# Feed-forward of a decoder layer: row normalisation moved to ScalarE, the down projection's wait split

## The diff under test

The normalised row is formed as x * rstd + shift by ScalarE, instead of (x - mean) * rstd by VectorE. POOL forms the shift, -mean * rstd, in two more steps after rstd. On ScalarE the operation stands at the end of the body. VectorE's operations keep their order otherwise. TensorE turns y between the two halves of h, and the down projection waits for h's first half before its first matmul, and for the second half before its ninth.

```diff
 # POOL
+            nc.gpsimd.memset(minus_one[:], -1.0).then_inc(minus_one_ready, 1)
+            pool.wait_ge(minus_one_ready, 1)
...
                 nc.gpsimd.tensor_tensor(rstd[p][:], r0, u, ALU.mult).then_inc(rstd_ready, 1)
+                pool.wait_ge(rstd_ready, i)
+                if not (isinstance(i, int) and i == 1):
+                    pool.wait_ge(y_ready, i - 1)
+                nc.gpsimd.tensor_tensor(shift[:], mean_var[p][:, 0:1], rstd[p][:], ALU.mult).then_inc(shift_step, 1)
+                pool.wait_ge(shift_step, 2 * i - 1)
+                nc.gpsimd.tensor_tensor(shift[:], shift[:], minus_one[:], ALU.mult).then_inc(shift_step, 1)
...
 # ScalarE
+            def normalise(i, p):
+
+                act.wait_ge(shift_step, 2 * i)
+                act.wait_ge(y_rounded, i)
+                nc.scalar.activation(y[:], x_in[p][:], ACT.Identity, bias=shift[:], scale=rstd[p][:]).then_inc(y_ready, 1)
...
                 if here:
                     silu(i, p, 3)
+                if ahead2:
+                    normalise(i + 2, p)
...
 # VectorE
-            def normalise(i, p):
-                dve.wait_ge(rstd_ready, i)
-                dve.wait_ge(y_rounded, i)
-                nc.vector.tensor_scalar(y[:], x_in[p][:], mean_var[p][:, 0:1], rstd[p][:], ALU.subtract,
-                                        ALU.mult).then_inc(y_ready, 1)
...
-
-                if ahead2:
-                    normalise(i + 2, p)
                 if here:
                     largest_h(i)
...
 # TensorE
-                pe.wait_ge(h_t_ready, 2 * i + 2)
                 for k in range(FC):
+                    if k % 8 == 0:
+                        pe.wait_ge(h_t_ready, 2 * i + k // 8 + 1)
                     last = mm(down_psum[:], h_t[:, k, :], down_w[:, k, :], start=(k == 0), stop=(k == FC - 1))
...
                 if before:
                     turn_h(i - 1, 0)
+                if ahead:
+                    turn_y(i + 1)
+                if before:
                     turn_h(i - 1, 1)
-                if ahead:
-                    turn_y(i + 1)
                 if here:
                     gate_up(i, p, 3)
```

More of the change, by code:

```diff
@@ L1468, in feed_forward @@
         y_q = sb("y_q", [P, D], I8)
+        shift = sb("shift", [P, 1])
+        minus_one = sb("minus_one", [P, 1])
         y_max = sb("y_max", [P, 1])
@@ L1500, in feed_forward @@
         rstd_ready = sem("rstd_ready")
+        minus_one_ready = sem("minus_one_ready")
+        shift_step = sem("shift_step")
         y_ready = sem("y_ready")
@@ L1858, in body @@
                     turn_h(i - 1, 0)
-                    turn_h(i - 1, 1)
                 if ahead:
                     turn_y(i + 1)
+                if before:
+                    turn_h(i - 1, 1)
                 if here:
```

## The program it belongs to

```python
x = x + attention(layernorm(x))
x = x + cross_attention(layernorm(x), ctx)
x = x + ffn(layernorm(x))              # the change is here

def layernorm(x): return (x - mean(x)) / sqrt(var(x) + 1e-5)
def act_quant(x):                      # per row
    scale = 127.0 / clip(max(abs(x)), 1e-5)
    return clip(round(x * scale), -128, 127) / scale
def ffn(x):                            # w_* are ternary after weight_quant
    gate = silu(act_quant(x) @ w_gate.T)
    up = act_quant(x) @ w_up.T
    return act_quant(gate * up) @ w_down.T
```

## Where the time went without the edit

| | |
|---|---|
| time, median of 3 runs | 1458.66 us (1457.28 to 1461.01) |
| profiled execution: its time, its span | 1457.89 us, 1456.1 us |
| TensorE matmuls busy | 1384.2 us, 95% |
| VectorE busy | 977.8 us, 67% |
| ScalarE busy | 808.8 us, 56% |
| POOL busy | 499.5 us, 34% |
| mean granted TensorE clock, share of full speed | 0.979 |

### One profiled run, no edit

How to read it: one execution, slowest core, us unless ns; L and a number is a source line. 1 busy time by engine, 2 the same in 40 slices (tenths; PEclk the granted TensorE clock), 3 DMA queues, 4 the chain that set the end, 5 groups by cost and what they waited for, 6 DMA issues and landing times. The chain is left out here.

```text
span 1456.1 us, 29418 instructions
## 1 busy us (share of the span) xinstructions
PE 1384.2 (95%) x10002; PEld 1095.5 (75%) x10042; DVE 977.8 (67%) x1953; ACT 808.8 (56%) x2099; POOL 499.5 (34%) x802
## 2 busy tenths in 40 slices
PE   6899999999999998959999999999995999999998
PEld 5788888888888886559999999999994444444443
DVE  4555556565566654348767776777664899999995
ACT  3566666666666666434344434443441666666665
POOL 4777777777777775200000000000000111111110
PEclk9899999999999999979999999999998999999999
DMA  6656766666666667176755665556534411122211
GB/s 205 162 150 162 179 171 168 160 167 167 167 167 167 163 173 202 50 207 196 225 198 178 197 211 186 176 194 213 177 101 134 161 67 65 65 71 80 65 65 44
DMA packets 110376, 220.43 MB, mean 151 GB/s; under 512 B 12832, under 2 KB 44048, under 8 KB 110320
## 3 DMA queue, kind: packets, MB, share of 16 engines
q1 hardware_dynamic: 110320, 219.70, 52.9%
HBM read 132.61 MB, written 28.31 MB: 111 GB/s over the span
## 5 line engine op out<-in xcount | busy, mean ns | idle before, releaser
L375 ACT ACTIVATE sa_probs<-sa_scores,sa_neg_max 112x224 f32<-112x224 f32 x256 | 118.8, 464 | 121.6 <-DVE sa_neg_max L500 121.6
L290 POOL TENSOR_TENSOR sa_probs<-sa_probs,sa_rsums 112x896 f32<-112x896 f32 x64 | 107.6, 1681 | 110.3 <-DVE sa_rsums L505 110.3
L43 POOL TENSOR_TENSOR rs_tmp<-mean_var,newton 112x2 f32<-112x2 f32 x32 | 6.3, 196 | 389.8 <-DVE mean_var L1218 384.2
L509 DVE COPY sa_probs_t<-sa_turned 112x336 f32<-112x336 f32 x128 | 64.2, 502 | 110.2 <-PE sa_turned L692 110.2
L1623 ACT ACTIVATE ff_gate<-ff_gate_psum,ff_scale_gate 128x512 f32<-128x512 f32 x112 | 74.4, 688 | 99.4 <-PE ff_gate_psum L1822 92.1
L1822 PE MATMUL ff_gate_psum<-ff_gate_w,ff_y_t 128*128 128x512 bf16 x421 | 110.9, 383 | 6.2 <-DMA ff_up_w<-w_ternary 4.8
L1828 PE MATMUL ff_up_psum<-ff_up_w,ff_y_t 128*128 128x512 bf16 x448 | 115.9, 381 | 0.0
L43 POOL TENSOR_TENSOR tile_tmp<-tile_mean_var,tile_newton 128x1 f32<-128x1 f32 x28 | 5.3, 189 | 316.2 <-DVE tile_mean_var L1668 257.6
L692 PE MATMUL sa_turned<-identity,sa_probs 112*112 112x112 f32 x768 | 97.4, 263 | 10.8 <-ACT sa_probs_t L384 8.2
L1344 PE MATMUL ca_bank<-ca_pt_hi,ca_ctx_hi 125*128 125x224 f32 x384 | 106.2, 276 | 1.5 <-DVE ca_pt_lo L1263 1.5
L1848 PE MATMUL ff_down_psum<-ff_down_w,ff_h_t 128*128 128x512 bf16 x435 | 102.0, 383 | 4.7 <-ACT ff_h_t L1633 2.0
(11 more groups left out here) (184 smaller groups left out, 4350.3 us busy)
## 6 DMA issues: line engine op xcount, KB each, us to landing
sa_stacked<-sa_parts SPq DMA_DIRECT2D x512, 112.0 KB, 2.3
ca_ctx_t_raw<-in_context_t SPq DMA_DIRECT2D x32, 750.0 KB, 8.1
ca_ctx_raw<-in_context SPq DMA_DIRECT2D x32, 750.0 KB
sa_w_raw<-in_w_pieces SPq DMA_DIRECT2D x16, 768.0 KB, 5.2
ca_w_piece<-in_w_pieces SPq DMA_DIRECT2D x16, 768.0 KB, 5.0
x_in<-in_x SPq DMA_DIRECT2D x16, 448.0 KB, 4.0
sa_x_res<-in_x SPq DMA_DIRECT2D x16, 448.0 KB, 4.7
x<-sa_x_out SPq DMA_DIRECT2D x16, 448.0 KB, 5.7
```

What stands on the lines that cost most here:

```text
L290: nc.gpsimd.tensor_tensor(probs[gp][:, :, 0:2 * T], probs[gp][:, :, 0:2 * T], late, ALU.mult)
L375: nc.scalar.activation(probs[gp][:, h, 0:2 * T], scores[0:T, h, 0:2 * T], ACT.Exp, bias=neg_max[gp][:, G + h:G + h + 1], accum_out=sums[gp ...
L509: nc.vector.tensor_copy(probs_t[gp][:, h, :], turned[1][0:T, 0:3 * T]).then_inc(turned_dve, 1)
```

## On the chip

Run time went up by 0.89%.

The changed kernel takes 1471.49 us (median of 4 runs, 1469.55 to 1472.37) against 1457.97 us of the kernel before beside it: 1.0089 of the time, 95% interval 1.0071 to 1.0107. It is 13.5 us slower. The profiled execution took 1471.36 us, with a span of 1469.5 us.

What follows compares the result with a forecast made beforehand. VectorE's loop was to bound the tile at 11.35 - 0.81 + 0.78, about 11.3 us; gains of some 0.05 us in each of about 26 tiles, 1.3 us, and about 1 us at the end gave 1456.2 us, between 1450.5 and 1461.5.

Steps and rivals of the forecast that it cites:

- most likely no change: Whole kernel: time within 0.3% of the kernel before, chance 0.49; faster by over 0.3% had 0.34, slower 0.17.
- The added delay: Feed-forward, inverse deviation to y's maximum: two more POOL steps, about 0.5 us, and ScalarE's longer pass, 0.25 us.
- The step that failed: VectorE's feed-forward loop: 0.75 to 0.8 us later, about its slack, so about 11.3 us a tile, with TensorE waiting.
- The two slacks: VectorE's steady waits in the feed-forward, for h's rounding 0.44 and the up product 0.37 us a tile; about 0.8 together.
- The prediction's 11.3 us: VectorE's loop per feed-forward tile after the change: 11.35 - 0.81 + 0.78, about 11.3 us.
- The rival named: Hand-offs POOL to ScalarE to VectorE cost 0.3 us more a tile: loop 11.6, time about 1464 us; slower had 0.17.
- TensorE alone: Feed-forward: with a wait per half of h and y's transposes between, TensorE would need about 0.4 us less a tile.
- The end: Last down projection: it starts on h's first half, which wins about 1 us.

## Review

### Why the prediction was wrong

The prediction was 1456.2 us with a range of 1450.5 to 1461.5, most likely no change; measured were 1471.5, 0.9% slower.

**The main cause.** Moving the normalisation to ScalarE lengthened the way from the row statistics to the residual by 0.8 us. SyncE issued the load of the next rows behind the output's store, which waits for the residual. So the later residual made the load later, the load made the statistics later, and the statistics the next residual. With the normalisation on VectorE and TensorE's part of the change alone, this ring was 11.26 us a tile; the 0.8 us came on top in full, and it was 12.07, where TensorE had set 11.35. With that load alone issued ahead of the store, the changed kernel took 1453.8 us in place of 1471.5, and 11.33 us a tile; the same edit in the kernel before changed nothing (1457.2 us against 1457.0). In whole kernels, both with TensorE's part of the change: moving the normalisation cost 21.5 us with the load behind the store (1450.0 to 1471.5) and 7.7 with it ahead (1446.1 to 1453.8). The change lost less than 21.5 because TensorE's part by itself gains 7.0.

**The added delay was sized rightly.** I had counted two more POOL steps, 0.5 us, and 0.25 us more for ScalarE's pass, together 0.75 to 0.8 us. From the start of the inverse deviation's last step to the start of y's maximum it was 0.81 us before (1306.15 to 1306.96) and 1.61 after (1315.96 to 1317.57): 0.80 us more, of which the two POOL steps are 0.54 (1315.96 to 1316.50).

**The step that failed** was "VectorE comes 0.75 to 0.8 us later, about what its slack was. Its loop then takes 11.35 - 0.81 + 0.78, about 11.3 us". It took the time VectorE waits as free for its whole loop, and put the load of the next rows at nothing, without a reason. The slack was read from VectorE's two waits for other engines, for h's rounding and for the up product, 0.44 and 0.37 us a tile, and both lie between the residual and the next statistics. Beside that stretch, from the same residual to the same statistics, runs a second path: store, load, load, landing. That path had next to no slack: in the kernel before the load landed only 0.02 to 0.33 us ahead of the statistics, 0.15 in the mean. It was in no list of steady waits, since almost nothing waited for it yet (0.1 us in all). The two slacks were used up as foreseen (11.0 us of waits for h's rounding became 0.2), but they could not shorten the other path, and VectorE waited 0.66 us a tile for the load instead.

The prediction's 11.3 us was right for the ring that it did see, from VectorE over POOL and ScalarE back to VectorE: with the load out of the way the tile took 11.33 us. And that ring is what keeps the move from being free: with the same early load and TensorE's part of the change, but the normalisation left on VectorE, the tile took 10.99 us and the kernel 1446.1.

**The rival named** was hand-offs from POOL to ScalarE to VectorE dearer by 0.3 us a tile, with 1464 us. It had the right sign and the wrong mechanism: the hand-offs cost what was forecast.

**TensorE's part** is the split wait of the down projection and y turned between h's halves. The estimate that TensorE alone would need about 0.4 us less a tile was near: 11.35 to 10.99 is 0.36, once neither the load nor ScalarE's hand-off held it. Alone, with the load still behind the store, this part brought 1450.0 us, and it too ended in waits for the load, at 11.26 us a tile.

**The end** was forecast as about 1 us won and was more. From the last statistics to the end of the span the three kernels without the split wait took 40.3 to 40.6 us, the four with it 37.2 to 38.5, so some 2 us less. The changed kernel is the 37.2; it owes 1.6 us to a higher TensorE clock in its last down projection, as told at the end.

**The order of issue.** SyncE's queue waited for the residual before the store, and the loads that stood behind it waited along:

```profile
SPq L1577 <- DVE ff_x_out L1754: 270.1, 26, 15.7
```

This is the only wait listed for that queue in the changed kernel, 270.1 us in 26 waits; the load's own condition, that its buffer be free, doesn't appear. The Trainium skill, on the page "DMA: Bandwidth & Descriptors", section "Anatomy of one DMA — SWDGE (gpsimd) path", says that a wait for a semaphore happens on the issuing sequencer, before the transfer is handed over. That section is about another issuing path than SyncE's, but the trace agrees, with the wait just shown.

The load's row in the timeline is 0.33 us long, and its landing comes 2.8 us after the issue in the median. The Trainium skill, on the page "Perfetto Trace Analysis", section "DMA Instruction — HWDGE (DVE, Sync)", says that a transfer's row shows the issue and not the movement of data; the trace agrees, with these two numbers. Read as an operation of 0.33 us, the load looks too small to matter.

### What to carry to other kernels

Slack belongs to a path and not to an engine: before lengthening an operation, follow its result all round to its own next start, over transfers as well as engines, and take the smallest slack of the parallel paths. A transfer that is in time by 0.1 us is in no list of waits; compare its landing with its reader's start. On a queue that issues in order, put the loads whose conditions have long been met ahead of the store that waits for the end of the tile.

### What the runs showed of the hardware that was not expected

The ring is not the same in all tiles. In the changed kernel SyncE issued the first load behind the store after 0.55 us in one tile (1307.83, 1308.38) and after 1.03 us in the next, and so on in turn:

```profile
1319.59 0.35 SPq L1577 DMA_DIRECT2D out<-ff_x_out  x1
...
1320.62 0.34 SPq L1568 DMA_DIRECT2D ff_x_res<-x  x1
```

The program's loop has two tiles in a round, and the longer gap goes with its end. In the changed kernel with the load ahead of the store the loop ends between the two loads, and there the longer gap is: 1.00 us from the load for the residual to that for the statistics in one tile, 0.59 in the next.

```profile
1297.40 0.33 SPq L1572 DMA_DIRECT2D ff_x_res<-x  x1
...
1298.40 0.34 SPq L1567 DMA_DIRECT2D tile_x<-x  x1
...
1308.58 0.33 SPq L1572 DMA_DIRECT2D ff_x_res<-x  x1
...
1309.17 0.33 SPq L1567 DMA_DIRECT2D tile_x<-x  x1
```

What at the loop's end takes the time, the branch or the new addresses, was not tested. In the changed kernel the longer gap lengthens every second round of the ring, which is why the mean tile is 12.07 us and the one shown above 11.91.

TensorE's granted clock fell at the very end in the kernel before and not in the changed one. The last down projection, before and after (stretch, its length in us, matmuls' busy us and number, granted clock as a share of 2.4 GHz, then the share and GB/s of the DMA engines):

```profile
1447.40:1452.80 5.40, 5.23 (x16) 0.69 0.00 0
```

```profile
1462.50:1466.20 3.70, 3.61 (x16) 1.00 0.00 0
```

The clock of 1.00 is the 2.4 GHz level; 0.69 is a mean of time at it and time at 1.2 GHz. Before the two turns of h and the down projection itself TensorE had waited 1.54, 0.21 and 1.50 us ahead of the slow one, and 1.54, 0.48 and 0.31 us ahead of the fast one. The shorter waits are no sufficient reason: in the kernel with TensorE's half alone the last wait was 0.27 us, and its last down projection took 5.04 us at a granted clock of 0.72 all the same. Why the clock held in the one trace stays open; it is 1.6 us of the 3.3 that the changed kernel's profiled execution won at its end.
